# A recommender's last pair of blocks in another order: products, top layer, chunk sizes and copies

### What does this kernel compute?

```python
h = jax.nn.relu(dense_x @ bw1 + bb1)                 # 13 -> 256
x_bottom = jax.nn.relu(h @ bw2 + bb2)                # 256 -> 128
field_idx = jnp.arange(NUM_SPARSE)[None, :]
sparse_embs = emb_tables[field_idx, sparse_x]        # 26 rows of 128 for each sample
combined = jnp.concatenate([x_bottom[:, None, :], sparse_embs], axis=1)   # 27 vectors
interactions = jnp.einsum('bfd,bgd->bfg', combined, combined)
rows, cols = np.triu_indices(N_FIELDS, k=1)
x_int = interactions[:, rows, cols]
x_final = jnp.concatenate([x_bottom, x_int], axis=-1)
t = jax.nn.relu(x_final @ tw1 + tb1)                 # -> 128
t = jax.nn.relu(t @ tw2 + tb2)                       # -> 64
return jax.nn.sigmoid(t @ tw3 + tb3)
```

### What was edited?

Only the last pair (blocks 30 and 31) and its chunk sizes are touched. On TensorE, pair 14's dense first-layer matmul, the bottom layer of pair 15 and block 29's second products come ahead of block 30's first transposes; block 30's first products come ahead of its third chunk's transposes; the first top layer of pair 14 follows block 31's first transposes, and its second and third layers are later too. Block 31's chunks are of 4, 3, 1, 2, 1, 1, 1 tiles (before: 4, 2, 2, 2, 1, 1, 1), with tile 12, whose rows are fetched one by one, as the third of them. VectorE takes 12 of the 16 pieces of block 31's first products (before 8), does the activations of the top layers between these copies, and ScalarE does pair 14's probabilities later. Pair 15's first layer goes into `bottom_bank`.

```diff
--- before.py
+++ after.py
@@ -47,10 +47,10 @@
     t_chunks = [(k, min(k + BANK // P, GATHERS)) for k in range(0, GATHERS, BANK // P)]
     NT = len(t_chunks)
 
-    t_last = [(0, 4), (4, 6), (6, 8), (8, 10), (GATHERS - 1, GATHERS), (10, 11), (11, 12)]
+    t_last = [(0, 4), (4, 7), (GATHERS - 1, GATHERS), (7, 9), (9, 10), (10, 11), (11, 12)]
     p_last = [(0, 8), (8, 12), (12, 16)]
     LAST = GATHERS - 1
-    V_PIECES = (8, 12, 8)
+    V_PIECES = (12, 12, 8)
 
     def segments(k0, k1):
 
@@ -383,13 +383,13 @@
                 shared_kept()
                 vectors(2 * i + 1, 1, 1, t_last)
                 vectors(2 * i + 1, 1, 2, t_last)
-                probability(i - 1)
                 last_kept(0)
                 vectors(2 * i + 1, 1, 3, t_last)
                 vectors(2 * i + 1, 1, 4, t_last)
                 vectors(2 * i + 1, 1, 5, t_last)
                 last_kept(1)
                 vectors(2 * i + 1, 1, 6, t_last)
+                probability(i - 1)
                 last_kept(2)
 
             act.wait_ge(s_direct_byte, 1)
@@ -451,10 +451,10 @@
                 nc.vector.tensor_scalar(vecs[:, :, :, 0], bottom_bank[:, 0:PAIR].rearrange("p (a s) -> p a s", a=2),
                                         bb2_sb, 0.0, ALU.add, ALU.max).then_inc(s_bottom, 1)
 
-            def relu1(i):
+            def relu1(i, bank=top1_bank):
 
                 dve.wait_ge(s_top1_sum, i + 1)
-                nc.vector.tensor_scalar(top1[:], top1_bank[:, 0:PAIR], tb1_sb, 0.0,
+                nc.vector.tensor_scalar(top1[:], bank[:, 0:PAIR], tb1_sb, 0.0,
                                         ALU.add, ALU.max).then_inc(s_top1, 1)
 
             def relu2(i):
@@ -477,22 +477,32 @@
                     last = nc.vector.tensor_copy(to, at)
                 last.then_inc(s_dots_v, 1)
 
-            def pair(i, pd, first=False, last=False):
+            def pair(i, pd, first=False):
                 if not first:
                     products_kept(1 - pd, 2 * i - 1, 1, 1)
                 bottom_relu(i)
                 products_kept(pd, 2 * i, 0, 0)
                 if not first:
                     relu1(i - 1)
-                products_kept(pd, 2 * i, 0, 1, range(QUADS - 1) if last else range(QUADS))
+                products_kept(pd, 2 * i, 0, 1)
                 if not first:
                     relu2(i - 1)
-                if last:
-                    for m in range(len(p_last)):
-                        last_kept(m)
-                else:
-                    hidden_relu(i + 1)
-                    products_kept(pd, 2 * i + 1, 1, 0)
+                hidden_relu(i + 1)
+                products_kept(pd, 2 * i + 1, 1, 0)
+
+            def last_pair(i):
+                dve.wait_ge(s_prod, NP * (2 * i))
+                bottom_relu(i)
+                products_kept(0, 2 * i - 1, 1, 1)
+                products_kept(1, 2 * i, 0, 0)
+                products_kept(1, 2 * i, 0, 1, range(QUADS - 1))
+                relu1(i - 1)
+                last_kept(0)
+                relu2(i - 1)
+                last_kept(1)
+                last_kept(2)
+                relu1(i, bottom_bank)
+                relu2(i)
 
             nc.vector.memset(vecs[:, :, :, VECS:QUAD], 0.0).then_inc(s_pad_zero, 1)
             nc.vector.memset(top2[TOP2:], 0.0).then_inc(s_pad_zero, 1)
@@ -512,9 +522,7 @@
             with dve.Fori(0, PAIRS // 2 - 1) as u:
                 pair(2 * u + 1, 1)
                 pair(2 * u + 2, 0)
-            pair(PAIRS - 1, 1, last=True)
-            relu1(PAIRS - 1)
-            relu2(PAIRS - 1)
+            last_pair(PAIRS - 1)
 
         @block.tensor
         def _(pe):
@@ -614,18 +622,28 @@
                     pe.wait_ge(s_top1, i)
                 nc.tensor.matmul(top1_bank[:, 0:PAIR], tw1_dense, vecs[:, :, :, 0], start=True, stop=False)
 
-            def layer1(i, pd, last=False):
-
-                if last:
-                    pe.wait_ge(s_dots_v, NP * B_LAST + len(p_last))
-                    pe.wait_ge(s_dots_a, 1 + len(p_last))
-                else:
-                    pe.wait_ge(s_dots_v, NP * 2 * (i + 1))
+            def layer1(i, pd):
+
+                pe.wait_ge(s_dots_v, NP * 2 * (i + 1))
                 for g in range(RUN):
                     last = nc.tensor.matmul(top1_bank[:, 0:PAIR], tw1_pair[:, g, :], dots[:, pd, g, :],
                                             start=False, stop=(g == RUN - 1))
                 last.then_inc(s_top1_sum, 1)
 
+            def last_layer1_dense(i):
+
+                pe.wait_ge(s_bottom, i + 1)
+                nc.tensor.matmul(bottom_bank[:, 0:PAIR], tw1_dense, vecs[:, :, :, 0], start=True, stop=False)
+
+            def last_layer1(i):
+
+                pe.wait_ge(s_dots_v, NP * B_LAST + len(p_last))
+                pe.wait_ge(s_dots_a, 1 + len(p_last))
+                for g in range(RUN):
+                    last = nc.tensor.matmul(bottom_bank[:, 0:PAIR], tw1_pair[:, g, :], dots[:, 1, g, :],
+                                            start=False, stop=(g == RUN - 1))
+                last.then_inc(s_top1_sum, 1)
+
             def layer2(i, first):
                 if not first:
                     pe.wait_ge(s_prob, i)
@@ -638,7 +656,7 @@
                 nc.tensor.matmul(top23_bank[0:1, 0:PAIR], tw3_sb, top2[:],
                                  start=True, stop=True).then_inc(s_top3_sum, 1)
 
-            def pair(i, pd, half=None, fetched=0, first=False, second=False, last=False):
+            def pair(i, pd, half=None, fetched=0, first=False, second=False):
 
                 transposes(2 * i, 0, 0, i, first)
                 if not first:
@@ -652,38 +670,51 @@
                 if not first:
                     layer1(i - 1, 1 - pd)
                 transposes(2 * i, 0, 3, i, first)
-                if last:
-                    last_transposes(0)
-                else:
-                    transposes(2 * i + 1, 1, 0, i, False, t_chunks, half, fetched)
+                transposes(2 * i + 1, 1, 0, i, False, t_chunks, half, fetched)
                 products(2 * i, 0, 1, first)
                 if not first:
                     layer2(i - 1, second)
-                if last:
-                    last_transposes(1)
-                    last_products(0, 0, 0, 4)
-                    last_transposes(2)
-                    last_products(1, 0, 4, 7)
+                hidden_layer(i + 1)
+                transposes(2 * i + 1, 1, 1, i, False)
+                transposes(2 * i + 1, 1, 2, i, False)
+                if not first:
                     layer3(i - 1)
-                    last_products(2, 0, 7, 8, end=True)
-                    last_products(2, 1, 8, 9)
-                    last_transposes(3)
-                    last_transposes(4)
-                    last_products(3, 1, 9, 12, end=True)
-                    layer1_dense(i, False)
-                    last_transposes(5)
-                    last_products(4, 2, 15, 16)
-                    last_transposes(6)
-                    last_products(5, 2, 12, 13)
-                    last_products(6, 2, 13, 15, end=True)
-                else:
-                    hidden_layer(i + 1)
-                    transposes(2 * i + 1, 1, 1, i, False)
-                    transposes(2 * i + 1, 1, 2, i, False)
-                    if not first:
-                        layer3(i - 1)
-                    products(2 * i + 1, 1, 0, False)
-                    transposes(2 * i + 1, 1, 3, i, False)
+                products(2 * i + 1, 1, 0, False)
+                transposes(2 * i + 1, 1, 3, i, False)
+
+            def last_pair(i):
+
+                pe.wait_ge(s_prob, i - 1)
+                layer1_dense(i - 1, False)
+                bottom_layer(i)
+                products(2 * i - 1, 1, 1, False)
+                transposes(2 * i, 0, 0, i, False)
+                transposes(2 * i, 0, 1, i, False)
+                products(2 * i, 0, 0, False)
+                transposes(2 * i, 0, 2, i, False)
+                transposes(2 * i, 0, 3, i, False)
+                products(2 * i, 0, 1, False)
+                last_transposes(0)
+                layer1(i - 1, 0)
+                last_products(0, 0, 0, 4)
+                last_transposes(1)
+                last_products(1, 0, 4, 8, end=True)
+                last_transposes(2)
+                layer2(i - 1, False)
+                last_transposes(3)
+                last_products(2, 2, 15, 16)
+                last_products(3, 1, 8, 11)
+                last_transposes(4)
+                last_products(4, 1, 11, 12, end=True)
+                last_layer1_dense(i)
+                last_transposes(5)
+                last_products(5, 2, 12, 13)
+                layer3(i - 1)
+                last_transposes(6)
+                last_products(6, 2, 13, 15, end=True)
+                last_layer1(i)
+                layer2(i, False)
+                layer3(i)
 
             pe.wait_ge(s_first, 16)
             hidden_layer(0)
@@ -697,10 +728,7 @@
```

(5 more changed lines are left out.)

### Where does the old version spend its time?

One profiled execution on the slowest core, in us unless ns is written; L12 is line 12 of the kernel. 1 busy time (PEld: TensorE's weight loads), 2 busy tenths in 40 slices (PEclk: granted clock), 3 DMA queues, 4 the chain that ended last, 5 costly groups with the idle time before them and its releaser, 6 DMA issues.

```text
span 521.2 us, 10707 instructions
## 1 busy us (share of the span) xinstructions
PE 371.3 (71%) x1888; PEld 306.6 (59%) x1888; DVE 280.3 (54%) x1122; ACT 90.7 (17%) x372; POOL 379.0 (73%) x406
## 2 busy tenths in 40 slices
PE   3556877767776687877767876767767767886775
PEld 1444766555664566756546764756656556774764
DVE  5156544556544466545466455466644466454563
ACT  1111121211211111121111111111111211211142
POOL 6777777777777777777777777777777777777750
PEclk9977767787777776766777577685876777575685
DMA  4222222222222222222222222222222222222210
GB/s 115 55 53 58 54 57 56 54 60 53 58 53 56 56 53 59 52 58 55 54 57 53 59 53 55 56 53 60 53 56 55 53 59 52 60 53 56 57 42 1
DMA packets 19859, 28.85 MB, mean 55 GB/s; under 512 B 10959, under 2 KB 13264, under 8 KB 19793
## 3 DMA queue, kind: packets, MB, share of 16 engines
q0 software_dynamic: 12800, 26.24, 19.4%
q1 hardware_dynamic: 4246, 1.67, 1.4%
q10 hardware_dynamic: 2760, 0.46, 0.5%
HBM read 28.31 MB, written 0.01 MB: 54 GB/s over the span
## 4 chain that ended last, share of the span: by engine, by line
POOL 49%; issue 19%; PE 17%; DMA 9%; ACTq 2%; DVE 1%; ACT 1%; POOLq 0%
POOL gathered L275 49%; PE p_wide L566 10%; DMA gathered<-in_emb,rows 9%; PE top_bank L625 4%; PE t_bank L551 2%; ACTq L326 2%; PE top_bank L638 1%; PE p_wide L605 1%; DVE dots L470 1%; ACT dots L310 1%; ACT vecs L295 1%; DVE dots L477 0%; ACTq L323 0%; DVE dots L499 0%; DVE top L463 0%
## 5 line engine op out<-in xcount | busy, mean ns | idle before, releaser
L275 POOL DMA_INDIRECT gathered<-in_emb,rows x400 | 378.3, 946 | 124.0 <-issue 116.4
L470 DVE COPY dots<-p_wide 26x56 f32<-26x56 f32 x988 | 241.7, 245 | 218.7 <-PE p_wide L566 203.4
L551 PE MATMUL t_bank<-ident,gathered 128*128 128x128 f32 x389 | 112.6, 356 | 134.1 <-DMA gathered<-in_emb,rows 133.3
L566 PE MATMUL p_wide<-vecs 128*128 128x104 f32 x992 | 190.0, 370 | 1.0 <-ACT vecs L295 0.3
L566 PEld LDWEIGHTS p_wide<-vecs 128*128 128x128 f32 x992 | 178.6, 278 | 12.7 <-issue 10.8
L551 PEld LDWEIGHTS t_bank<-ident,gathered 128*128 128x128 f32 x389 | 60.6, 169 | 176.7 <-DMA gathered<-in_emb,rows 161.2
L295 ACT COPY vecs<-t_bank 128x494 f32<-128x494 f32 (+5 forms) x329 | 78.0, 300 | 378.6 <-PE t_bank L551 289.1
L625 PE MATMUL top_bank<-dots,tw_pair 128*128 128x128 f32 x224 | 39.6, 349 | 1.9 <-DVE dots L477 1.9
L625 PEld LDWEIGHTS top_bank<-dots,tw_pair 128*128 128x128 f32 x224 | 38.9, 268 | 2.1 <-DVE dots L477 2.1
L524 PE MATMUL bottom_bank<-first_sb 13*128 (+1 forms) x64 | 11.8, 306 | 4.2 <-DMA first_sb<-in_first 4.2
L524 PEld LDWEIGHTS bottom_bank<-first_sb 13*128 13x128 f32 x64 | 8.7, 193 | 6.7 <-DMA first_sb<-in_first 4.2
(11 more groups left out here) (33 smaller groups left out, 48.2 us busy)
## 6 DMA issues: line engine op xcount, KB each, us to landing
direct<-in_emb SPq DMA_DIRECT2D x1172, 0.5 KB
direct<-in_emb ACTq DMA_DIRECT2D x876, 0.5 KB
gathered<-in_emb,rows POOLq DMA_INDIRECT x400, 2.9
tw_pair<-in_pair_weights SPq DMA_DIRECT2D x1, 448.0 KB, 4.4
square_sb<-in_square SPq DMA_DIRECT2D x1, 227.5 KB, 3.0
index_sb<-in_index SPq DMA_DIRECT2D x1, 195.0 KB, 3.1
direct_at<-direct_byte SPq DMA_DIRECT2D x9, 0.5 KB, 3.5
first_sb<-in_first SPq DMA_DIRECT2D x1, 117.0 KB
```

Of the source, the lines that this page charges most:

```text
L275: nc.gpsimd.indirect_dma_start(gathered[:, par, k, :], None, table, bass.IndirectOffsetOnAxis(rows[:, b * GATHERS + k:b * GATHERS + k + 1] ...
L470: last = nc.vector.tensor_copy(to, at)
L551: last = nc.tensor.transpose(t_bank[c % 2][:, (k - k0) * P:(k - k0 + 1) * P], at, ident[:])
L566: last = nc.tensor.matmul(p_wide[m][:, cols:cols + QUADS * FIELDS], four.rearrange("p j f -> p (j f)"), four[:, :, 1:VECS], start=True, st ...
```

### What were the times without the change?

| what | value |
| --- | --- |
| time before, median of 3 | 521.78 us (521.75 to 522.07) |
| the profiled execution | 523.24 us, its span 521.2 us |
| PE busy | 371.3 us (71%) |
| DVE busy | 280.3 us (54%) |
| ACT busy | 90.7 us (17%) |
| POOL busy | 379.0 us (73%) |
| mean granted TensorE clock | 0.726 of full speed |

### What happened to the run time?

The edit cost 0.57% of the run time.

| kernel | median | of | over the kernel before (95% interval) |
| --- | --- | --- | --- |
| before | 522.04 us | 5 runs | |
| after | 525.20 us (524.37 to 525.42) | 5 runs | ratio 1.0057 (1.0042 to 1.0072) |

What follows compares the result with a forecast made beforehand. The end was taken as bound by a chain from ScalarE's first vectors of block 30 through row fetches to products and copies. Terms +3.2 + 2.4 - 1.2 + 1.0 - 2.2 = +3.2 us gave 525.0 us, range 522.6 to 526.8.

Steps and rivals of the forecast that it cites:

- The total: Whole kernel: 525.0 us predicted, range 522.6 to 526.8; chances faster 0.08, same 0.10, slower 0.82.
- The late start of ScalarE's row fetches: Block 30: its first transposes end at about 485.2, not 482.0, so ScalarE's chain starts and ends 3.2 us later.
- The first layer behind block 30's second products: Pair 14's first layer no longer fills TensorE's wait for ScalarE: up to 2.4 us more for block 31's first products.
- a wait that goes away: Last pair: the third layer's wait goes away, about 1.2 us less.
- VectorE's copies: Block 31's first products: VectorE's copies then bind, 12 for 8 where 8 took 2.14 us, 1.0 us more.
- The last term: VectorE's next 12 copies (2.51 us) overlap less of the late tiles, as product waits of about 3 us shrink: -2.2 us.
- the way to the other side: Last pair: ScalarE's 3.2 us absorbed as VectorE's block 31 gaps vanish and last layers run at full clock; 521.0 us.

### Why the sum came out and its steps did not

The main cause is the new order of TensorE's work in the last pair, by two parts of it. Pair 14's first layer of seven matmuls was moved out of the time in which TensorE waits for ScalarE and put behind block 30's second products. And block 31's chunks lost their head start: before, every chunk but the fourth was transposed ahead of the products of the chunk before it; after, only the fourth is. With both undone and all else of the change kept, the kernel took 520.54 us, 0.9972 of the kernel before (0.9960 to 0.9983), against 1.0057 (1.0042 to 1.0072) with both in. Each was also shown alone in the kernel before: the late layer took it to 525.00 us (1.0051), the lost head start to 523.51 us (1.0036). Added up, 3.0 and 1.5 us less the 1.45 us that the rest of the change gains make some 3.1 us, and 3.2 us were measured.

Point by point:

- **The total** was forecast at 525.0 us, slower; measured were 525.20 us. That the 3.2 us came out is luck: several terms were off, one was missing, and the errors cancelled. The sum is no proof of its steps.
- **The late start of ScalarE's row fetches (+3.2 us), named as the term that hurts: real, but too large.** It was worked out as if block 29's second products, moved ahead of block 30's first transposes, would take 3.58 us, as at the lower clock level of the trace before. In the trace after they took 1.93 us, at full granted clock, and ScalarE had block 30's fourth vectors 1.1 us later, counted from the last gather. In the traces of five other kernels with the same order up to there the products took 1.93 to 2.75 us and the vectors came 1.0 to 2.4 us later than in the kernel before. The delay is handed on to the products, which wait for these vectors (5.1 us in the trace after). But undoing it alone gained nothing: with block 30's first transposes put back ahead of those products the kernel took 525.17 us, the same. In its trace the fourth vectors came 1.5 us earlier and VectorE's first copies of block 31 1.3 us earlier; then the granted clock fell to 0.50 at 512 us, where it was 1.00 in the kernel after, and this execution was 0.8 us faster than the profiled one of the kernel after. Why the median did not move is not shown. In the kernel of 520.54 us the moved products are still in; what putting the transposes back is worth there was not tried.
- **The first layer behind block 30's second products (+2.4 us, less 1.2 us for a wait that goes away): right in kind, too small.** Once the head start was restored, putting the layer back was worth 3.0 us (523.57 to 520.54 us). The forecast said that the products ahead of it may run at the lower clock level, but put that at nothing: they took 3.74 us where they took 2.03 us before, 1.7 us more. In the 3.0 us the clock is contained too: the products took 2.54 us for 3.74 us, and pair 15's first layer 2.08 us for 3.36 us.
- **The chunks' order was missing from the sum.** If the transposes of the next chunk are issued ahead of the products of this one, ScalarE copies the next chunk out of one PSUM bank while TensorE works on this chunk's products. The kernel before had it so for all chunks but the fourth; the kernel after lets TensorE wait for ScalarE five times in block 31 (3.2 us in all) where it was twice (2.7 us). With the head start restored it was twice again, 1.1 us, and the kernel 1.6 us faster (525.20 to 523.57 us; the ratios are 1.0057 and 1.0029). The lines of the diff showed it: most `last_transposes` now stand directly ahead of their own `last_products`. The Trainium skill, page "Perfetto Trace Analysis", section "Matmuls", asks for independent groups of matmuls to rotate through PSUM banks so that the emptying of one overlaps the next. The traces agree that this overlap pays (1.1 us of waits for 3.2 us): the two transpose banks were there in both kernels, and the order of issue let them work at once.
- **VectorE's copies (12 for 8, +1.0 us): off the chain.** The 12 copies took 3.06 us for 2.14 us, as forecast, but in the kernel after VectorE still idled 0.6 us before its next 12 and 0.7 us before the last eight: TensorE's products came last. They bind more once TensorE is faster: pair 15's first layer waited 2.6 us for them in the kernel with the head start restored, and 1.9 us in the kernels before and after.
- **The last term (-2.2 us, for VectorE's next 12 copies, whose wait for products would shrink): near in size, by another way.** VectorE's wait before these copies did shrink, from 2.2 to 0.6 us, but it was no 2.2 us won. Counted from the last gather, block 31's first products started 4.8 us late, VectorE's first copies of them 4.2 us, pair 15's first layer 3.6 us and the last activation 3.0 us: 1.8 us were won back, the last 0.6 us of it in pair 15's layers, of which the second and third ran at full granted clock. This is what the forecast had named as the way to the other side, and it did part of that.
- **What hid in the change was a gain.** The rest of it (early products, chunk sizes, the 12 to 4 split, the places of the second and third layer) with both costly parts undone makes the kernel 1.45 us faster. Which of these brings it was not tried. Two things in the traces bear on it. Block 31's second part of the products waited 2.2 us before, while ScalarE did eight copies; with four copies and the head start no such wait is over 0.6 us. And pair 15's first layer took 2.08 us in the profiled execution of this kernel for 3.33 us in the kernel before, by the granted clock alone, so that the clock may have a large share of this gain.

What stays open is the clock's share of the late layer's 3.0 us. Of the 2.7 us between the two profiled executions, with the layer late and with it put back, 1.3 us are pair 15's first layer at another level. Two runs with 7 extra matmuls meant to hold the level (526.89 us in the kernel after, 525.18 us in the kernel before with the layer late) failed to hold it where it was needed, and tell nothing on it.

### What carries over to other kernels?

When a diff reorders one engine's queue, read two things off it before any duration: which pieces used to fill a wait and now stand behind it, and whether every producer of the other engine's input is still issued one step ahead of its consumer. Price a piece that moves at both clock levels: here 3.58 us were counted for products that took 1.93 us, and 2.03 us for products that took 3.74 us. Follow a delay from step to step by a mark that both executions share; a total that comes out right doesn't show that its terms did. Undo the costly parts together as well as alone: here the late layer undone alone was 4.2 us slower than the kernel after, and both parts undone were 4.7 us faster.

### What did the hardware show that was not expected?

- A change of order can come with another level of TensorE's clock for the whole tail. With pair 14's first layer put back alone, the granted clock of the profiled execution was 0.50 from 504 us to the end and single runs spread from 523.2 to 531.4 us; the fastest had the highest mean granted clock of the six (0.751 for 0.716 to 0.738), though a trace shows the level only for one of them. The kernel after, busy without a break from 497.7 to 505.4 us, had 1.00 from 504 to 512 us. The Trainium skill, page "TensorE: Matmul & The Clock Gate", section "What's actually happening", has it that the throttled level is the default and activity releases it. The rows agree: both levels, 0.50 and 1.00, are there, and the level rose in the long unbroken stretch (0.78 on average from 502 to 504 us).
- Extra activity does not reliably help. 7 extra matmuls ahead of block 30's second products, with TensorE idle for 2.7 us behind them, left the products at 3.74 us, and the kernel after took 1.7 us more (1.2 us of the 2.7 us between the profiled executions were there before these matmuls ran). 9 extra matmuls behind the layer put back, with 0.9 us idle, came with products of 2.03 us and a median 4.5 us below that of the same order without them (0.65% by the ratios).
- The same products can run at either level in kernels whose order is the same up to them. Block 29's second products took 1.93 us in three traces and 2.40 to 2.75 us in three others, and the fourth vectors came with them, 4.7 to 3.4 us ahead of the last gather.
